# A gated graph network on 8 cores: first-segment products pass by pass, VectorE's order in that segment, and per-tile statistics for batch 0

## The chip, the cores and the metric

One Trainium2 chip, all 8 cores, one launch. Every core runs the same program on its own share of the batches (four of the 32). The metric is the device time of the slowest core in microseconds.

## What is computed

The reference, cut to what matters. `adj` is 256 x 256, `x` is 32 x 256 x 256, all float32; the biases and weights are inputs too.

```python
h = relu(layernorm(x))                      # over the last axis
for _ in range(3):
    a_in = a_out = einsum('nm,bmd->bnd', adj, h)
    av = concatenate([a_in, a_out], axis=-1)
    z = sigmoid(lin(av, w3) + lin(h, u3))
    r = sigmoid(lin(av, w4) + lin(h, u3))   # u3 in both
    hv = tanh(lin(av, w5) + lin(r * h, u5))
    h = (1.0 - z) * h + z * hv
out = x + h
```

Since both halves of `av` are the same, the two halves of W3, W4 and W5 are added first.

## The kernel before

**Work and segments.** A core's four batches are two groups of two (GB = 2). A batch has 256 rows, two tiles of 128 (NCH = 2), so a group has four tiles i = 0 to 3 (RB = 4). The three steps of the two groups alternate: segments s = 0 to 5, segment s is step s // 2 of group s % 2. While TensorE does one group's products, the other group's state is finished, transposed and bounced through memory.

**Split products.** Each matrix M is kept as two: `mat_hi`, M rounded by ScalarE, and `mat_lo`, M - mat_hi by VectorE. The state is split likewise: `nat_hi`, `nat_lo` for the rows as they lie (the aggregation's operand), `hT_hi`, `hT_lo` for the transposed state, `a_hi`, `a_lo` for the aggregate, `rh_hi`, `rh_lo` for r*h. A product takes three matmuls, hi*hi, lo*hi and hi*lo, which add up in PSUM (`triple`, L313 to L315).

**TensorE, segment 0.** 13 matmuls on a tile of ones (WARM_UPS) while nothing has landed. `turn(0, 0)` transposes batch 0; `first_aggregate(0)` multiplies with adj; then six more matmuls on ones (BRIDGE, L439), a wait for mat_lo of U3, `first_u3(0)`; the same for batch 1 without a bridge; then `r_product(0)` (W4), W5, W34 (the difference of W3 and W4, put on top of r's sum so as to make z) and U5. Then `turn(1, b)` and `aggregate_group(1)`, the second group's aggregation, and segment 1 begins with the U3 products, which wait for hT_lo of both batches of group 1 (`hT_split`).

**VectorE, segment 0.** Written out by hand at the end of its block: statistics of batch 0's tiles (bn_stats, L656), mean and variance (L662), variance plus eps (L667), normed (L681) once GpSimd has raised the variance to -0.5 (L296), nat_lo (L687), mat_lo of adj (L719), hT_lo of batch 0 (L701), the same for batch 1 with mat_lo of U3 between, then sums of halves (L707), hT_lo of batch 1, mat_lo of W4, a_lo (L724), mat_lo of W5, the sum of W3, `w_diff` (L713), biases, the second group's statistics, r*h (L731), mat_lo of U5, `neg_mean_rstd` (L673), rh_lo (L736), nat_lo of the second group in one instruction of 1024 columns (L694).

**ScalarE, segment 0.** In order: mat_hi of adj, nat_hi of batch 0 (L516), hT_hi of batch 0 (L536), mat_hi of U3, the same for batch 1, mat_hi of W4, a_hi (L547), mat_hi of W5, copies of the turned state (L542), mat_hi of W34, r, mat_hi of U5, rh_hi (L561), normed of the second group tile by tile (L522), its rounding in one instruction of 1024 columns (L529), z (L569), hv (L575), hT_hi of group 1. It waits for sources, so a rounding starts when its sum is done.

**VectorE behind hv.** delta = hv - h (L742), z * delta (L748), then in segment 1 the two hT_lo of group 1 (L701), then the rest of the state.

**The tail.** The last segment makes hv in natural layout, tile by tile: ScalarE's tanh (L646), VectorE's z_hv = z * hv (L878) and y_out = kept + z_hv (L873, `make_result`), and a store for each tile; `kept` comes from GpSimd (L306). SyncE issues tiles 0 to 2, ScalarE the last.

**How instructions wait.** Every instruction with a consumer raises a semaphore at its end, and every consumer waits for a count, on its own engine too. Each engine's instructions run in the order written, so one that waits holds what stands behind it.

## Time and profile before

| | us |
|---|---|
| runs of the kernel before | 122.62, 123.05, 133.85 (median 123.05) |
| the profiled execution | 121.99 |
| its span on the slowest core | 120.4 |
| spans of the 8 cores | 120.1 to 120.4 |
| TensorE busy | 112.7 (94%) |
| VectorE busy | 82.2 (68%) |
| ScalarE busy | 60.8 (51%) |
| GpSimd busy | 7.4 (6%) |

A time is the device time of the slowest core. The span is from the first to the last instruction in the profile, on core 5 here; the profiled execution's own time is what the span and the launch around it take. Starts are counted from the span's start. Two instructions of an engine overlap by their fill and drain, so their starts lie closer together than their durations.

### The profile page before, as it was taken

How to read it: one execution, taken by the hardware profiler on the slowest of the kernel's cores; microseconds unless marked ns; L12 is line 12 of the kernel's file. 1: busy time of each engine (PE TensorE's matmuls, PEld its weight loads, DVE VectorE, ACT ScalarE, POOL GpSimd, SP SyncE). 2: the span in 40 equal slices, each digit the busy share in tenths (PEclk: the TensorE clock that was granted, in tenths of full speed). 3: DMA queues.
4: the chain of work that ended last, by engine and by line, in shares of the span. 5: the costliest groups of instructions: out<-in, count | busy, mean ns of one | idle time of the engine just before them, and what ended most of it. 6: DMA issues, size and time to landing. Idle time of an engine off the chain costs nothing.

```text
span 120.4 us, 1950 instructions; the slowest of 8 cores (120.1 to 120.4 us)
## 1 busy us (share of the span) xinstructions
PE 112.7 (94%) x587; PEld 95.1 (79%) x587; DVE 82.2 (68%) x150; ACT 60.8 (51%) x100; POOL 7.4 (6%) x16
## 2 busy tenths in 40 slices
PE   4978989999999999999999999999999999999960
PEld 3756977888988888988888978888988889888960
DVE  0468799974999807988419698159787088846672
ACT  3152593599656547166373258272564561176050
POOL 4202000300000000000000000000000000000530
PEclk9999999999999999999999999999999999999997
DMA  2999900000004520025400107300225100255404
GB/s 68 156 276 311 315 10 8 0 3 0 0 0 178 124 52 0 0 87 141 113 7 5 63 29 180 79 0 0 87 101 143 25 0 0 90 144 118 170 21 163
DMA packets 9516, 9.83 MB, mean 82 GB/s; under 512 B 1185, under 2 KB 7073, under 8 KB 9506
## 3 DMA queue, kind: packets, MB, share of 16 engines
q1 hardware_dynamic: 9074, 9.45, 27.3%
q10 hardware_dynamic: 432, 0.26, 0.8%
q8 instruction: 5, 0.08, 0.3%
q14 instruction: 5, 0.04, 0.1%
HBM read 6.04 MB, written 3.67 MB: 81 GB/s over the span
## 4 chain that ended last, share of the span: by engine, by line
PE 82%; DVE 6%; issue 4%; DMA 2%; POOL 1%; ACT 1%; DVEq 1%; ACTq 0%; POOLq 0%
PE ps_r L313 14%; PE ps_r L315 14%; PE ps_r L314 14%; PE ps_h L314 9%; PE ps_h L315 9%; PE ps_h L313 9%; PE ps_a L313 4%; PE ps_a L314 4%; PE ps_a L315 4%; DMA x_in<-dram_x 2%; POOL rstd L296 1%; DVE stats L656 1%; DVE hT_lo L701 1%; DVE normed L681 1%; DVE nat_lo L687 1%
## 5 line engine op out<-in xcount | busy, mean ns | idle before, releaser
L313 PE MATMUL ps_r<-a_hi,mat_hi 128*128 128x512 f32 x48 | 19.1, 398 | 0.0
L315 PE MATMUL ps_r<-a_hi,mat_lo 128*128 128x512 f32 x48 | 19.0, 397 | 0.0
L314 PE MATMUL ps_r<-a_lo,mat_hi 128*128 128x512 f32 x48 | 19.0, 395 | 0.0
L775 DVE TENSOR_TENSOR nat_lo<-moved,nat_hi 128x512 fp32r<-128x512 f32 x8 | 5.2, 688 | 15.7 <-ACT nat_hi L589 15.7
L547 ACT ACTIVATE a_hi<-ps_a 128x512 fp32r<-128x512 f32 x12 | 7.1, 599 | 15.7 <-PE ps_a L315 15.6
L569 ACT ACTIVATE z<-ps_r,bias_z 128x512 f32<-128x512 f32 x12 | 8.2, 689 | 11.6 <-PE ps_r L315 11.6
L313 PE MATMUL ps_r<-hT_hi,mat_hi 128*128 128x512 f32 (+1 forms) x28 | 10.4, 373 | 1.1 <-DVE mat_lo L719 0.5
L313 PE MATMUL ps_a<-mat_hi,nat_hi 128*128 128x256 f32 x40 | 11.4, 284 | 0.0
L315 PE MATMUL ps_a<-mat_hi,nat_lo 128*128 128x256 f32 x40 | 11.3, 281 | 0.0
L314 PE MATMUL ps_a<-mat_lo,nat_hi 128*128 128x256 f32 x40 | 11.2, 281 | 0.0
L555 ACT ACTIVATE r<-ps_r,bias_r 128x512 f32<-128x512 f32 x12 | 8.2, 689 | 6.0 <-PE ps_r L315 6.0
L313 PEld LDWEIGHTS ps_r<-a_hi,mat_hi 128*128 128x128 f32 x48 | 9.0, 188 | 2.3 <-issue 0.3
L315 PEld LDWEIGHTS ps_r<-a_hi,mat_lo 128*128 128x128 f32 x48 | 9.0, 188 | 2.2
L314 PEld LDWEIGHTS ps_r<-a_lo,mat_hi 128*128 128x128 f32 x48 | 9.1, 189 | 2.1
L724 DVE TENSOR_TENSOR a_lo<-ps_a,a_hi 128x512 fp32r<-128x512 f32 x12 | 8.2, 689 | 3.3 <-ACT a_hi L547 3.3
L314 PE MATMUL ps_r<-hT_lo,mat_hi 128*128 128x512 f32 (+1 forms) x28 | 10.1, 362 | 0.0
L315 PE MATMUL ps_r<-hT_hi,mat_lo 128*128 128x512 f32 (+1 forms) x28 | 10.1, 362 | 0.0
L731 DVE TENSOR_TENSOR rh<-r,hT 128x512 f32<-128x512 f32 x12 | 8.1, 690 | 2.9 <-ACT r L555 2.8
L561 ACT ACTIVATE rh_hi<-rh 128x512 fp32r<-128x512 f32 x12 | 7.5, 634 | 2.6 <-DVE rh L731 2.3
L736 DVE TENSOR_TENSOR rh_lo<-rh,rh_hi 128x512 fp32r<-128x512 f32 x12 | 8.1, 690 | 0.8 <-ACT rh_hi L561 0.2
L306 POOL TENSOR_TENSOR kept<-x_in,zh_less_h 128x256 f32<-128x256 f32 x4 | 2.8, 735 | 88.4 <-DVE zh_less_h L863 88.4
L314 PE MATMUL ps_h<-a_lo,mat_hi 128*128 128x512 f32 x20 | 8.0, 398 | 0.0
(114 smaller groups left out, 247.6 us busy)
## 6 DMA issues: line engine op xcount, KB each, us to landing
bounce<-blocks SPq DMA_DIRECT2D x10, 256.0 KB, 2.0
moved<-bounce SPq DMA_DIRECT2D x38, 64.0 KB, 2.3
w_nat<-dram_w SPq DMA_DIRECT2D x3, 512.0 KB, 8.3
u_nat<-dram_u SPq DMA_DIRECT2D x2, 256.0 KB, 7.8
x_in<-dram_x SPq DMA_DIRECT2D x1, 512.0 KB, 9.2
dram_out<-y_out SPq DMA_DIRECT2D x1, 512.0 KB, 3.2
dram_out<-y_out SPq DMA_DIRECT2D x3, 128.0 KB, 2.0
x_in<-dram_x SPq DMA_DIRECT2D x2, 128.0 KB, 2.5
```

What stands on the lines that cost most here:

```text
L306: nc.gpsimd.tensor_tensor(kept[:, i], x_in[1][:, i], zh_less_h[:, i], ALU.subtract).then_inc(kept_ready, 1)
L313: pe.matmul(dst, st_hi, mv_hi, start=first, stop=False, skip_group_check=True)
L314: pe.matmul(dst, st_hi, mv_lo, start=False, stop=False, skip_group_check=True)
L315: return pe.matmul(dst, st_lo, mv_hi, start=False, stop=last, skip_group_check=True)
L547: nc.scalar.activation(a_hi[:, c, :], ps_a[:, c, :], ACT.Copy).then_inc(a_hi_ready, 1)
L555: nc.scalar.activation(r[:, o, :], ps_r[:, o, :], ACT.Sigmoid, bias=bias_r[:, o:o + 1]).then_inc(r_ready, 1)
L561: nc.scalar.activation(rh_hi[:, c, :], rh[:, c, :], ACT.Copy).then_inc(rh_hi_ready, 1)
L569: nc.scalar.activation(z[:, o, :], ps_r[:, o, :], ACT.Sigmoid, bias=bias_z[:, o:o + 1]).then_inc(z_ready, 1)
L724: nc.vector.tensor_tensor(a_lo[:, c, :], ps_a[:, c, :], bits(a_hi[:, c, :]), ALU.subtract).then_inc(a_split, 1)
L731: nc.vector.tensor_tensor(rh[:, c, :], r[:, c, :], hT[q][:, c, :], ALU.mult).then_inc(rh_ready, 1)
L736: nc.vector.tensor_tensor(rh_lo[:, c, :], rh[:, c, :], bits(rh_hi[:, c, :]), ALU.subtract).then_inc(rh_split, 1)
L775: nc.vector.tensor_tensor(chunk(nat_lo[q], k), moved_chunk(q, k), chunk(bits(nat_hi[q][:]), k), ALU.subtract).then_inc(nat_split, 1)
```

## The change

- TensorE: `first_aggregate` and `first_u3` go pass by pass: four hi*hi products first, waiting only for the hi parts, then the four with nat_lo or hT_lo, then the four with mat_lo. `r_product(0)` becomes `first_r`, hi*hi by chunk of the aggregate, then mat_lo and a_lo for each half of the output. The bridge is gone. The number of real products is the same.
- Batch 0: each tile has its own mean and variance, variance plus eps, and power.
- VectorE: hT_lo of batch 0 stands behind batch 1's variance; the sums of W5 and W3 stand behind a_lo.
- The second group's rounding and nat_lo are two instructions of 512 columns each, one for each batch, and ScalarE rounds batch 0 before it normalises batch 1.
- The tail: y_out of a tile directly behind its z_hv, no longer one tile later.

```diff
@@ -296,9 +295,10 @@
                 nc.gpsimd.tensor_tensor(rstd[q][:, part], var_eps[q][:, part], neg_half[:, part],
                                         ALU.pow).then_inc(rstd_ready, 1)
-            for b in range(GB):
-                inverse_root(0, batch(b), b + 1)
-            inverse_root(1, slice(0, RB), GB + 1)
+            for i in range(NCH):
+                inverse_root(0, slice(i, i + 1), i + 1)
+            inverse_root(0, batch(1), NCH + 1)
+            inverse_root(1, slice(0, RB), NCH + 2)
             for i in range(RB):
@@ -358,36 +358,62 @@
             def first_aggregate(b):
                 half = slice(b * N, (b + 1) * N)
+
+                def one_pass(nat, mat, first, stop):
+                    for c in range(KC):
+                        for m in range(NCH):
+                            mm = pe.matmul(ps_a[:, c, half], nat[0][:, b * NCH + m, c * P:(c + 1) * P],
+                                           mat[:, ADJ, m, :], start=first and b == 0 and m == 0,
+                                           stop=stop and m == NCH - 1, skip_group_check=True)
+                        if stop:
+                            mm.then_inc(agg_done, 1)
+
                 pe.wait_ge(mat_hi_ready, ADJ + 1)
-                for m in range(NCH):
-                    i = b * NCH + m
-
-                    pe.wait_ge(first_split, i + 1)
-                    for c in range(KC):
-                        cols = slice(c * P, (c + 1) * P)
-
-                        pe.matmul(ps_a[:, c, half], nat_hi[0][:, i, cols], mat_hi[:, ADJ, m, :],
-                                  start=i == 0, stop=False, skip_group_check=True)
-                        pe.matmul(ps_a[:, c, half], nat_lo[0][:, i, cols], mat_hi[:, ADJ, m, :],
-                                  start=False, stop=False, skip_group_check=True)
+                pe.wait_ge(first_hi_ready, (b + 1) * NCH)
+                one_pass(nat_hi, mat_hi, True, False)
+                pe.wait_ge(first_split, (b + 1) * NCH)
+                one_pass(nat_lo, mat_hi, False, False)
                 pe.wait_ge(mat_ready, ADJ + 1)
-                for c in range(KC):
-                    for m in range(NCH):
-                        mm = pe.matmul(ps_a[:, c, half], nat_hi[0][:, b * NCH + m, c * P:(c + 1) * P],
-                                       mat_lo[:, ADJ, m, :], start=False, stop=b == GB - 1 and m == NCH - 1,
-                                       skip_group_check=True)
-                    if b == GB - 1:
-                        mm.then_inc(agg_done, 1)
+                one_pass(nat_hi, mat_lo, False, b == GB - 1)
             def first_u3(b):
                 half = slice(b * N, (b + 1) * N)
+
+                def one_pass(mat, turned_state, first):
+                    for o in range(KC):
+                        for k in range(KC):
+                            pe.matmul(ps_r[:, o, half], mat[:, U3, k, o * P:(o + 1) * P],
+                                      turned_state[0][:, k, half], start=first and b == 0 and k == 0,
+                                      stop=False, skip_group_check=True)
+
+                pe.wait_ge(hT_hi_ready, b + 1)
+                pe.wait_ge(mat_hi_ready, U3 + 1)
+                one_pass(mat_hi, hT_hi, True)
                 pe.wait_ge(hT_split, b + 1)
+                one_pass(mat_hi, hT_lo, False)
+                pe.wait_ge(mat_ready, U3 + 1)
+                one_pass(mat_lo, hT_hi, False)
+
+            def first_r():
+
+                def one(o, k, mat, a, last):
+                    return pe.matmul(ps_r[:, o, :], mat[:, W4, k, o * P:(o + 1) * P], a[:, k, :],
+                                     start=False, stop=last, skip_group_check=True)
+
+                pe.wait_ge(mat_hi_ready, W4 + 1)
+                for k in range(KC):
+                    pe.wait_ge(a_hi_ready, k + 1)
+                    for o in range(KC):
+                        one(o, k, mat_hi, a_hi, False)
+                pe.wait_ge(mat_ready, W4 + 1)
                 for o in range(KC):
-                    cols = slice(o * P, (o + 1) * P)
                     for k in range(KC):
-                        triple(ps_r[:, o, half], mat_hi[:, U3, k, cols], mat_lo[:, U3, k, cols],
-                               hT_hi[0][:, k, half], hT_lo[0][:, k, half], b == 0 and k == 0, False)
+                        one(o, k, mat_lo, a_hi, False)
+                    for k in range(KC):
+                        pe.wait_ge(a_split, k + 1)
+                        mm = one(o, k, mat_hi, a_lo, k == KC - 1)
+                    mm.then_inc(r_pre_done, 1)
             def u3_product(s, o, k):
                 return product(ps_r, U3, o, hT_hi[s % GROUPS], hT_lo[s % GROUPS], k, k == 0, False)
@@ -435,15 +461,11 @@
             turn(0, 0)
             first_aggregate(0)
-            for _ in range(BRIDGE):
-                pe.matmul(ps_h[:, 0, :], ones[:, 0:P], ones[:], start=True, stop=True, skip_group_check=True)
-            pe.wait_ge(mat_ready, U3 + 1)
             first_u3(0)
             turn(0, 1)
             first_aggregate(1)
             first_u3(1)
-            pe.wait_ge(mat_ready, W4 + 1)
-            r_product(0)
+            first_r()
             pe.wait_ge(mat_ready, W5 + 1)
             hv_products(0, W5)
             pe.wait_ge(mat_ready, W34 + 1)
@@ -454,7 +476,7 @@
             for b in range(GB):
                 turn(1, b)
-            pe.wait_ge(second_split, 1)
+            pe.wait_ge(second_split, GB)
             aggregate_group(1)
             for s in range(1, SEGS):
...
-            def round_second():
-
-                for b in range(GB):
-                    act.wait_ge(normed_ready[1][b], NCH)
-                nc.scalar.activation(nat_hi[1][:], normed[1][:], ACT.Relu).then_inc(second_hi_ready, 1)
+            def round_second(b):
+
+                act.wait_ge(normed_ready[1][b], NCH)
+                nc.scalar.activation(nat_hi[1][:, batch(b)], normed[1][:, batch(b)],
+                                     ACT.Relu).then_inc(second_hi_ready, 1)
             def round_turned(q, batches):
@@ -610,9 +632,10 @@
             make_r(0)
             round_matrix(U5, loaded["u5"], 16)
             round_rh(0)
-            for i in range(RB):
-                normalise_second(i)
-            round_second()
+            for b in range(GB):
+                for i in range(RB)[batch(b)]:
+                    normalise_second(i)
+                round_second(b)
             make_z(0)
             make_hv(0)
...
             def normalise_first(b):
-                dve.wait_ge(rstd_ready, b + 1)
                 for i in range(RB)[batch(b)]:
+                    dve.wait_ge(rstd_ready, min(i, NCH) + 1)
                     nc.vector.tensor_scalar(normed[0][:, i], x_in[0][:, i], mean_var[0][:, i, 0:1],
                                             rstd[0][:, i:i + 1], ALU.subtract, ALU.mult).then_inc(normed_ready[0][b], 1)
...
-            def split_second():
-
-                dve.wait_ge(second_hi_ready, 1)
-                nc.vector.scalar_tensor_tensor(out=nat_lo[1][:], in0=normed[1][:], scalar=0.0,
-                                               in1=bits(nat_hi[1][:]), op0=ALU.max,
+            def split_second(b):
+
+                dve.wait_ge(second_hi_ready, b + 1)
+                nc.vector.scalar_tensor_tensor(out=nat_lo[1][:, batch(b)], in0=normed[1][:, batch(b)], scalar=0.0,
+                                               in1=bits(nat_hi[1][:, batch(b)]), op0=ALU.max,
                                                op1=ALU.subtract).then_inc(second_split, 1)
@@ -779,29 +802,29 @@
             for i in range(NCH):
                 dve.wait_ge(x0_loaded[i], 16)
                 statistics(0, slice(i, i + 1))
-            mean_variance(0, batch(0), 2)
-            variance_eps(0, batch(0), 1)
+                mean_variance(0, slice(i, i + 1), i + 1)
+                variance_eps(0, slice(i, i + 1), i + 1)
             normalise_first(0)
             split_first(0)
             split_first(1)
             split_matrix(ADJ)
-            split_turned(0, 0)
             dve.wait_ge(x0_loaded[2], 16)
             statistics(0, batch(1))
             mean_variance(0, batch(1), 3)
-            variance_eps(0, batch(1), 2)
+            variance_eps(0, batch(1), 3)
+            split_turned(0, 0)
             split_matrix(U3)
             normalise_first(1)
             split_first(2)
             split_first(3)
             sum_halves("w4")
-            sum_halves("w5")
             split_turned(0, 1)
             split_matrix(W4)
             split_a(0, 0)
             split_a(0, 1)
+            sum_halves("w5")
+            sum_halves("w3")
             split_matrix(W5)
-            sum_halves("w3")
             difference()
             dve.wait_ge(loaded["bias"], 16 * 2)
...
-            variance_eps(1, slice(0, RB), 3)
+            variance_eps(1, slice(0, RB), 4)
-            split_second()
+            for b in range(GB):
+                split_second(b)
@@ -876,9 +900,7 @@
                 dve.wait_ge(hv_nat_ready, i + 1)
                 nc.vector.tensor_tensor(z_hv[:, i], ps_z_nat(i), hv_nat[:, i], ALU.mult).then_inc(z_hv_ready, 1)
-                if i:
-                    make_result(i - 1)
-            make_result(RB - 1)
+                make_result(i)
 # ---- launch ----
```

VectorE, from the sum of W4 to w_diff in segment 0 (`mat_lo<-w5_sum` is the low part of W5, `hT_lo0` that of the turned state of batch 1). Before:

```order
L707 TENSOR_TENSOR w4_sum<-w4_nat 128x512
L707 TENSOR_TENSOR w5_sum<-w5_nat 128x512
L701 SCALAR_TENSOR_TENSOR hT_lo0<-ps_t,hT_hi0 128x2x256
L719 TENSOR_TENSOR mat_lo<-w4_sum,mat_hi 128x512
L724 TENSOR_TENSOR a_lo<-ps_a,a_hi 128x512 x2
L719 TENSOR_TENSOR mat_lo<-w5_sum,mat_hi 128x512
L707 TENSOR_TENSOR w3_sum<-w3_nat 128x512
L713 TENSOR_TENSOR w_diff<-w3_sum,w4_sum 128x512
```

VectorE, the same place of the kernel changed:

```order
L730 TENSOR_TENSOR w4_sum<-w4_nat 128x512
L724 SCALAR_TENSOR_TENSOR hT_lo0<-ps_t,hT_hi0 128x2x256
L742 TENSOR_TENSOR mat_lo<-w4_sum,mat_hi 128x512
L747 TENSOR_TENSOR a_lo<-ps_a,a_hi 128x512 x2
L730 TENSOR_TENSOR w5_sum<-w5_nat 128x512
L730 TENSOR_TENSOR w3_sum<-w3_nat 128x512
L742 TENSOR_TENSOR mat_lo<-w5_sum,mat_hi 128x512
L736 TENSOR_TENSOR w_diff<-w3_sum,w4_sum 128x512
```

The sum of W5 went from ahead of hT_lo to behind a_lo, and the sum of W3 from behind mat_lo of W5 to ahead of it.

ScalarE, from rh_hi of segment 0 to the turned state of the second group. Before:

```order
L561 ACTIVATE rh_hi<-rh 128x512 x2
L522 ACTIVATE normed1<-x_in1,neg_mean_rstd,rstd1 128x256 x4
L529 ACTIVATE nat_hi1<-normed1 128x1024
L569 ACTIVATE z<-ps_r,bias_z 128x512 x2
L575 ACTIVATE hv<-ps_h,bias_h 128x512 x2
L536 ACTIVATE hT_hi1<-ps_t 128x2x256 x2
```

ScalarE, the same place of the kernel changed:

```order
L583 ACTIVATE rh_hi<-rh 128x512 x2
L544 ACTIVATE normed1<-x_in1,neg_mean_rstd,rstd1 128x256 x2
L550 ACTIVATE nat_hi1<-normed1 128x512
L544 ACTIVATE normed1<-x_in1,neg_mean_rstd,rstd1 128x256 x2
L550 ACTIVATE nat_hi1<-normed1 128x512
L591 ACTIVATE z<-ps_r,bias_z 128x512 x2
L597 ACTIVATE hv<-ps_h,bias_h 128x512 x2
L558 ACTIVATE hT_hi1<-ps_t 128x2x256 x2
```

One rounding became two, the first of them between the two pairs of normed.

VectorE, the last tiles (`z_hv` the product, `y_out1` the result). Before:

```order
L863 SCALAR_TENSOR_TENSOR zh_less_h<-ps_t,moved1 128x256 x4
L878 TENSOR_TENSOR z_hv<-ps_t,hv_nat 128x256 x2
L873 TENSOR_TENSOR y_out1<-kept,z_hv 128x256
L878 TENSOR_TENSOR z_hv<-ps_t,hv_nat 128x256
L873 TENSOR_TENSOR y_out1<-kept,z_hv 128x256
L878 TENSOR_TENSOR z_hv<-ps_t,hv_nat 128x256
L873 TENSOR_TENSOR y_out1<-kept,z_hv 128x256 x2
```

VectorE, the same place of the kernel changed:

```order
L887 SCALAR_TENSOR_TENSOR zh_less_h<-ps_t,moved1 128x256 x4
L902 TENSOR_TENSOR z_hv<-ps_t,hv_nat 128x256
L897 TENSOR_TENSOR y_out1<-kept,z_hv 128x256
L902 TENSOR_TENSOR z_hv<-ps_t,hv_nat 128x256
L897 TENSOR_TENSOR y_out1<-kept,z_hv 128x256
L902 TENSOR_TENSOR z_hv<-ps_t,hv_nat 128x256
L897 TENSOR_TENSOR y_out1<-kept,z_hv 128x256
L902 TENSOR_TENSOR z_hv<-ps_t,hv_nat 128x256
L897 TENSOR_TENSOR y_out1<-kept,z_hv 128x256
```

Each result now stands directly behind the product that it reads.

## Rows read from the trace of the kernel before

**Rows 1.** Busy time by stretch, core 5: PE, PEld, DVE, ACT, POOL, PEclk, DMA share, GB/s

```profile
100.00:110.00 10.00, 10.00 (x60) 8.78 (x59) 7.17 (x12) 4.54 (x7) 0.00 (x0) 1.00 0.37 97
```

**Rows 2.** Timeline of TensorE, 0 to 40 us: start, us, operation, idle before

```profile
1.73 5.39 PE L431 MATMUL ps_h<-ones 128*128 128x512 f32 x13 [1.73 <-POOL ones L283]
...
8.41 0.36 PE L369 MATMUL ps_a<-mat_hi,nat_hi 128*128 128x256 f32 x1 [0.86 <-DVE nat_lo L687]
...
9.93 1.55 PE L439 MATMUL ps_h<-ones 128*128 128x512 f32 x6
11.98 0.35 PE L313 MATMUL ps_r<-hT_hi,mat_hi 128*128 128x256 f32 x1 [0.50 <-DVE mat_lo L719]
...
16.13 0.36 PE L313 MATMUL ps_r<-hT_hi,mat_hi 128*128 128x256 f32 x1 [0.48 <-DVE hT_lo L701]
...
26.07 0.39 PE L313 MATMUL ps_h<-rh_hi,mat_hi 128*128 128x512 f32 x1
...
32.51 0.28 PE L315 MATMUL ps_a<-mat_hi,nat_lo 128*128 128x256 f32 x1
32.87 0.47 PE L313 MATMUL ps_r<-hT_hi,mat_hi 128*128 128x512 f32 x1
```

**Rows 3.** Timeline of ScalarE, 0 to 45 us

```profile
6.79 0.63 ACT L511 ACTIVATE mat_hi<-adj_nat 128x512 fp32r<-128x512 f32 x1 [3.44 <-DMA adj_nat<-dram_adj_t]
...
14.88 0.63 ACT L511 ACTIVATE mat_hi<-w_sum 128x512 fp32r<-128x512 f32 x1
...
24.85 2.08 ACT L522 ACTIVATE normed<-x_in,neg_mean_rstd,rstd 128x256 f32<-128x256 f32 x4
27.02 1.06 ACT L529 ACTIVATE nat_hi<-normed 128x1024 fp32r<-128x1024 f32 x1
27.99 1.25 ACT L569 ACTIVATE z<-ps_r,bias_z 128x512 f32<-128x512 f32 x2
29.12 1.27 ACT L575 ACTIVATE hv<-ps_h,bias_h 128x512 f32<-128x512 f32 x2
```

**Rows 4.** Timeline of VectorE, 0 to 25 us

```profile
6.12 0.74 DVE L681 TENSOR_SCALAR normed<-x_in,mean_var,rstd 128x256 f32<-128x256 f32 x2 [0.97 <-POOL rstd L296]
...
9.12 0.69 DVE L701 SCALAR_TENSOR_TENSOR hT_lo<-ps_t,hT_hi 128x512 fp32r<-128x512 f32 x1
...
11.03 0.69 DVE L719 TENSOR_TENSOR mat_lo<-u_nat,mat_hi 128x512 fp32r<-128x512 f32 x1
12.39 0.74 DVE L681 TENSOR_SCALAR normed<-x_in,mean_var,rstd 128x256 f32<-128x256 f32 x2 [0.67 <-POOL rstd L296]
...
14.10 1.29 DVE L707 TENSOR_TENSOR w_sum<-w_nat 128x512 f32<-128x512 f32 x2
...
15.90 0.68 DVE L719 TENSOR_TENSOR mat_lo<-w_sum,mat_hi 128x512 fp32r<-128x512 f32 x1
...
19.16 0.69 DVE L713 TENSOR_TENSOR w_diff<-w_sum 128x512 f32<-128x512 f32 x1 [0.17 <-DVE w_sum L707]
...
24.55 0.15 DVE L673 SCALAR_TENSOR_TENSOR neg_mean_rstd<-mean_var,rstd 128x4 f32<-128x4 f32 x1
```

**Rows 5.** Timeline of GpSimd: the power of batch 1

```profile
11.24 1.04 POOL L296 TENSOR_TENSOR rstd<-var_eps,neg_half 128x2 f32<-128x2 f32 x1 [5.23 <-DVE var_eps L667]
```

**Rows 6.** Timeline of VectorE behind hv of segment 0, 29 to 33 us

```profile
29.92 0.69 DVE L742 TENSOR_TENSOR delta<-hv,hT 128x512 f32<-128x512 f32 x1 [0.51 <-ACT hv L575]
30.71 0.69 DVE L748 TENSOR_TENSOR delta<-z,delta 128x512 f32<-128x512 f32 x1
31.32 1.28 DVE L701 SCALAR_TENSOR_TENSOR hT_lo<-ps_t,hT_hi 128x512 fp32r<-128x512 f32 x2
```

**Rows 7.** Timeline of VectorE in the tail, 114 to 119 us

```profile
114.83 0.42 DVE L878 TENSOR_TENSOR z_hv<-ps_t,hv_nat 128x256 f32<-128x256 f32 x1 [1.30 <-ACT hv_nat L646]
...
116.98 0.42 DVE L878 TENSOR_TENSOR z_hv<-ps_t,hv_nat 128x256 f32<-128x256 f32 x1
117.32 0.75 DVE L873 TENSOR_TENSOR y_out<-kept,z_hv 128x256 f32<-128x256 f32 x2
```

More of the change, by code:

```diff
@@ L19 @@
 WARM_UPS = 13
-BRIDGE = 6
 ADJ, U3, W4, W5, W34, U5 = range(6)
@@ L520, in normalise_second @@
                 act.wait_ge(neg_mean_rstd_ready, 1)
-                act.wait_ge(rstd_ready, GB + 1)
+                act.wait_ge(rstd_ready, NCH + 2)
                 nc.scalar.activation(normed[1][:, i], x_in[1][:, i], ACT.Identity, bias=neg_mean_rstd[:, i:i + 1],
                                      scale=rstd[1][:, i:i + 1]).then_inc(normed_ready[1][i // NCH], 1)
-            def round_second():
-                for b in range(GB):
-                    act.wait_ge(normed_ready[1][b], NCH)
-                nc.scalar.activation(nat_hi[1][:], normed[1][:], ACT.Relu).then_inc(second_hi_ready, 1)
+            def round_second(b):
+                act.wait_ge(normed_ready[1][b], NCH)
+                nc.scalar.activation(nat_hi[1][:, batch(b)], normed[1][:, batch(b)],
+                                     ACT.Relu).then_inc(second_hi_ready, 1)
             def round_turned(q, batches):
@@ L670, in negate_mean @@
             def negate_mean():
-                dve.wait_ge(rstd_ready, GB + 1)
+                dve.wait_ge(rstd_ready, NCH + 2)
                 nc.vector.scalar_tensor_tensor(out=neg_mean_rstd[:], in0=mean_var[1][:, :, 0], scalar=-1.0,
```

## The prediction

> **What bounds the kernel now.** I read the view by stages first. From 100 to 110 us TensorE is busy for 10.00 of 10.00 us while VectorE and ScalarE have room [rows 1]; the stretches before it back to 40 us read the same. In a kernel like that nothing done to another engine counts, unless TensorE waits for it. So the second view was TensorE's timeline, for its pauses. The reader sees four before 17 us: 0.86 us until nat_lo, six products on a tile of ones (the bridge, 1.55 us, worth nothing to the result), 0.50 us until mat_lo of U3, and 0.48 us until hT_lo [rows 2]. After that there is one seam: the second group's aggregation issues its last product at 32.51 us, and the U3 products of segment 1 start at 32.87 us. From there to the tail the stream has no hole. The third view was the timelines of VectorE and ScalarE, to see who is just in time for that seam.
>
> **The ceiling.** All that can be won on TensorE before 17 us is the bridge and the pauses: 0.86 + 1.55 + 0.50 + 0.48 = 3.4 us less what can't go. The first pause can't go: adj lands at 6.79 us, ScalarE rounds it and then the first tile, and only then is there anything to multiply [rows 3]. It shrinks by about 0.2 us, since the first pass needs nat_hi and no longer nat_lo.
>
> **Per-tile statistics.** normed of batch 0 ends at 6.86 us (6.12 + 0.74), while ScalarE is occupied with adj until about 7.4 us [rows 3, 4] (it starts the first tile's rounding 0.54 us behind 6.79). Two powers of one column in place of one of two columns are not in the trace. From one side, they cost nothing: a power of two columns took 1.04 us at 11.24 us [rows 5], and one column should take no more. From the other, if each takes that 1.04 us one after the other, normed's second tile ends near 7.4 us, and its consumer reads at about 7.7 us. Both ends are hidden by adj. I take 0; the range keeps 0 to 0.3 us for cores where adj lands sooner.
>
> **VectorE's order, first part.** hT_lo of batch 0 stood ahead of batch 1's statistics; it now stands behind the variance. Its place is worth one pitch, 0.60 us (two sums of 0.69 us take 1.29 us, so they start 0.60 apart). So the power moves from 11.24 to 10.64 and normed of batch 1 from 12.39 to 11.79 [rows 4, 5]. hT_lo and mat_lo of U3 now fill the wait for the power: 10.43, 11.03, free at 11.63. That is a lead of 0.60 us.
>
> **TensorE in the first segment.** Passes of four 256-column products at 0.12 us: hi 8.25 to 8.8, lo to 9.3, mat_lo of adj (VectorE ends it near 9.2) to 9.95. U3 hi waits for its rounding and starts near 10.2; lo at 11.3; mat_lo at 11.95, done 12.45. Turn and three passes of batch 1: nat_hi at 13.2, done 14.75. U3 of batch 1 until 16.2, R of 12 products at 0.234 us until 19.0. The W4 products then end at 19.0 instead of 20.45 us. So TensorE is 1.3 to 1.45 us early there. The number is large, but it is worth only what the next waits leave of it.
>
> **VectorE's order, second part.** sum of W5 went from ahead of hT_lo to behind a_lo. The lead of 0.60 us has to pass through here.
> - sum of W4 13.50 to 14.19. ScalarE starts its rounding 0.09 us later, 14.28, and takes 0.63 us: 14.91 [rows 3].
> - VectorE does hT_lo at 14.10 and is free at 14.70, but mat_lo of W4 can start only at 15.00: idle 0.30 us. Before, the second sum covered it.
> - a_lo twice, 15.60 and 16.20. sum of W5 16.80 to 17.49; its rounding 17.58 to 18.21; sum of W3 17.40, free at 18.00; mat_lo of W5 at 18.30: idle 0.30 us again.
> - w_diff 18.90 instead of 19.16 [rows 4]. It waited for the sum of W3 just ahead of it, 0.86 us from start to start where the pitch is 0.60; with mat_lo of W5 between them these 0.26 us go. Lead: 0.60 - 0.30 - 0.30 + 0.26 = 0.26 us.
> From there VectorE has no idle time until 24.55 us, so the small neg_mean_rstd starts at 24.29, and normed of the second group on ScalarE at 24.59 instead of 24.85 [rows 3, 4]. rh_lo likewise: the U5 products start near 25.2 instead of 26.07 us [rows 2]; TensorE's 1.3 us have become 0.87 us.
>
> **ScalarE's split rounding.** Before, four normed (2.08 us) and one rounding of 1024 columns, z at 27.99: 3.14 us from the first normed [rows 3]. Now two normed (four take 2.08 us at a pitch of 0.50, so the second ends 1.09 us after the first starts), 0.09 us of wait, a rounding of 512 columns (pitch 0.54), two normed, 0.09 us, again 0.54: 1.18 + 0.54 + 1.18 + 0.54 = 3.44 us. So z starts at 24.59 + 3.44 = 28.03 us, 0.03 us later than before. hv follows z in the same queue (29.12 to 29.15), and delta follows hv, then zdelta, then the two hT_lo [rows 3, 6]. TensorE ends the aggregation near 31.95 us and then waits for hT_lo until about 32.9 us. Expected gain at the seam: -0.03 us. This is where everything won ahead of it goes.
>
> A page bears on this split. The Trainium skill, "VectorE: DVE Perf Modes", section on the TRN2 errata, says that VectorE and ScalarE pay a fixed latency for each instruction, so that many small tiles pay it often; with its ScalarE row of 224 cycles at 1.2 GHz the second instruction would cost an estimated 0.19 us. The sum goes by the rows, whose 0.30 us hold the second instruction and a wait of 0.09 us.
>
> **The tail.** Before, VectorE does z_hv(i), then result(i-1): no instruction waits for the one in front. They start 0.34 us apart (116.98, 117.32), and z_hv is paced by TensorE's 0.72 us. The last result runs from 117.66 to 118.07 [rows 7]. Now result(i) waits for z_hv(i). Two rows show what such a wait costs: zdelta, with one semaphore, starts 0.10 us behind delta's end (0.79 apart, 0.69 long) [rows 6]; w_diff, with two, starts 0.17 us behind the sum's end [rows 4]. result has two semaphores, so I take 0.17 and keep 0.10 as the other end. A tile then costs z_hv 0.42 + 0.17 and result 0.34: 0.93 us, above 0.72. From 114.83: z_hv at 115.76, 116.69, 117.62, the last result at 118.21 instead of 117.66: +0.55 us. By the other end (0.86 a tile) it is 117.93: +0.27 us. The stores' issues lie further apart, which could bring the last landing 0.1 us nearer at best.
>
> **Sum.** Profiled execution 121.99 us (span 120.4 plus 1.6 around it), +0.03 at the seam, +0.55 at the tail: 122.6 us. The three times shown are 122.62, 123.05 and 133.85; beside the profiled one, 122.62 is the middle of the lower three. On that, +0.6 gives 123.2 us. A measurement of this kernel can tell about 2% (2.5 us) from no change, so I forecast no change.
>
> **Rivals.**
> - *The lead is carried.* If VectorE does not stand idle for those two 0.30 us (rounding sooner in place) and the split costs only the second instruction's 0.1 us, the seam moves by 0.60 + 0.26 - 0.10 = 0.76 us, the tail takes 0.55: -0.2 us, 122.4. For: hT_lo and hv are a chain, each starting as soon as the one ahead is done. Against: the first sum to the rounding's end is 0.63 + 0.09 + 0.69 in the rows. 25%.
> - *The tail gains instead of losing.* If a wait within VectorE costs nothing, result(i) starts 0.34 us behind z_hv(i), the last at 117.32 instead of 117.66: -0.34, in all -0.3 us, 122.3. Against it stand both pairs above, 0.79 and 0.86 us apart where the pitch is 0.60 [rows 4, 6]. 7%. The Trainium skill, "VectorE: DVE Perf Modes", section "The DRAIN you can't avoid", says that a semaphore behind each of eight copies cost nothing extra; read as a rule for waits, it leads here, and the trace disagrees with that reading by 0.19 to 0.26 us a pair.
> - *TensorE's clock falls (slower).* Thirteen warm-up products took 5.39 us, 0.41 each; the six of the bridge 0.23 each [rows 2]: the levels 1.2 and 2.4 GHz. Without the bridge, pauses of about 0.25, 0.55 and 0.2 us follow one another between 9.9 and 12.7 us. If the clock drops at 10 us for half of the 48 products that follow up to 16.2 us, they take twice 0.12: +2.9 us. The lead of 1.3 us covers part: +1.6, with the tail +2.2, 124.8 us. It decides once more than 1.3 us of work run at the low level. Against: the pause of 0.86 us in the same stretch did nothing to the speed of the products behind it. 6%. The Trainium skill, "TensorE: Matmul & The Clock Gate", section on HAM oscillation, tells of streams that fall back in pauses, which is this rival's mechanism; no row here shows it.
> - *The change doesn't do what it says*: the passes still wait where they waited. Then the seam is the same too, and the time +0.6 us; only the trace tells it.
>
> **How the numbers follow.** Forecast 0.58 (own range 122.3 to 123.7: the tail's two ends, and the base between 121.99 and 123.05), lead carried 0.25, tail gains 0.07, clock 0.06, others 0.04. The range 121.9 to 124.4 reaches down to the rivals at -0.3 us on a low base (121.99), and up to a small part of the clock's case. Faster by over 2% would take 2.5 us; even a lead of 1.45 us wholly carried is 1.2%: 0.02. Slower by over 2%: the worst of the clock, 0.04. Within: 0.94.
>
> **What would show it.** In the profile after: normed of batch 1 at 11.8 us, no bridge, the W4 products done at 19.0; idle 0.3 us ahead of mat_lo of W4 and of W5; w_diff near 18.9; z at 28.0; a pause of TensorE of about 0.9 us ahead of 32.9 us, ended by hT_lo; z_hv to z_hv 0.86 to 0.93 us in the tail. I am wrong if the U3 products of segment 1 start before 32.4 us, if the products of 8 to 17 us take 0.2 us each, or if the last z_hv and the last result start less than 0.5 us apart.

## The result and the profile after

The changed kernel takes 123.2 us (median of 19 runs) against 122.85 us: a ratio of 1.004, with an interval of 1.0024 to 1.0057. By the medians that is 0.35 us slower, by the ratio 0.5 us (0.3 to 0.7 us), and no change at 2%. Ratios, here and below, compare only executions in the faster of two states that the chip shows, so they can differ a little from the ratio of the medians. The forecast was 123.2 us.

The page of the changed kernel, busy time of each engine, its slowest core being core 1:

```profile
span 121.9 us, 1958 instructions; the slowest of 8 cores (119.9 to 121.9 us)
PE 111.8 (92%) x581; PEld 93.7 (77%) x581; DVE 82.8 (68%) x152; ACT 60.7 (50%) x101; POOL 7.5 (6%) x17
```

The cores lie 2.0 us apart, where the kernel before had them within 0.3 us. On the slowest core most of it is in the first row of ScalarE's timeline, core 1:

```profile
7.83 0.63 ACT L533 ACTIVATE mat_hi<-adj_nat 128x512 fp32r<-128x512 f32 x1 [4.49 <-DMA adj_nat<-dram_adj_t]
...
25.51 1.09 ACT L544 ACTIVATE normed<-x_in,neg_mean_rstd,rstd 128x256 f32<-128x256 f32 x2
26.69 0.63 ACT L550 ACTIVATE nat_hi<-normed 128x512 fp32r<-128x512 f32 x1
27.23 1.08 ACT L544 ACTIVATE normed<-x_in,neg_mean_rstd,rstd 128x256 f32<-128x256 f32 x2
28.40 0.63 ACT L550 ACTIVATE nat_hi<-normed 128x512 fp32r<-128x512 f32 x1
28.93 1.25 ACT L591 ACTIVATE z<-ps_r,bias_z 128x512 f32<-128x512 f32 x2
```

adj is rounded at 7.83 us here and between 5.24 and 7.44 us on the other cores; before, at 6.79 us on the core shown [rows 3]. On cores where adj comes late, everything behind it follows at a fixed distance, so times from here on are counted from that rounding, on such cores. The profiled executions are not typical ones: this one took 123.62 us, 0.4 above its kernel's median, and that of the kernel before 121.99 us, 0.9 below.

The rest of ScalarE's rows is the split rounding: 28.93 - 25.51 = 3.42 us from the first normed to z (3.44 us on core 5), 3.14 before.

TensorE's timeline, core 1:

```profile
9.22 0.71 PE L365 MATMUL ps_a<-mat_hi,nat_hi 128*128 128x256 f32 x4 [1.50 <-ACT nat_hi L538]
...
12.31 0.70 PE L386 MATMUL ps_r<-hT_lo,mat_hi 128*128 128x256 f32 x4 [0.73 <-DVE hT_lo L724]
...
20.05 0.47 PE L313 MATMUL ps_h<-a_hi,mat_hi 128*128 128x512 f32 x1
...
26.10 0.47 PE L313 MATMUL ps_h<-rh_hi,mat_hi 128*128 128x512 f32 x1 [0.20 <-DVE rh_lo L759]
...
30.08 0.36 PE L313 MATMUL ps_a<-mat_hi,nat_hi 128*128 128x256 f32 x1
...
33.81 0.47 PE L313 MATMUL ps_r<-hT_hi,mat_hi 128*128 128x512 f32 x1 [0.62 <-DVE hT_lo L724]
```

W5 starts 12.2 us behind adj's rounding instead of 13.7: TensorE is 1.4 us ahead. At U5 it is 1.0 us ahead (18.27 instead of 19.28). The second group's aggregation starts at 30.08 us, 0.26 us behind the end of the second nat_lo (29.13 + 0.69, in the next rows), and here TensorE is only 0.6 us ahead (22.25 us behind adj instead of 22.88). At the seam it pauses 0.62 us for hT_lo, and U3 of segment 1 starts 33.81 - 7.83 = 25.98 us behind adj, where 32.87 - 6.79 = 26.08 stood before [rows 2, 3]. Of 1.4 us, 0.1 is left.

VectorE's timeline, core 1:

```profile
11.47 0.69 DVE L724 SCALAR_TENSOR_TENSOR hT_lo<-ps_t,hT_hi 128x512 fp32r<-128x512 f32 x1
12.08 0.68 DVE L742 TENSOR_TENSOR mat_lo<-u_nat,mat_hi 128x512 fp32r<-128x512 f32 x1
12.68 0.73 DVE L704 TENSOR_SCALAR normed<-x_in,mean_var,rstd 128x256 f32<-128x256 f32 x2
...
15.89 0.69 DVE L742 TENSOR_TENSOR mat_lo<-w_sum,mat_hi 128x512 fp32r<-128x512 f32 x1 [0.23 <-ACT mat_hi L533]
...
19.21 0.69 DVE L742 TENSOR_TENSOR mat_lo<-w_sum,mat_hi 128x512 fp32r<-128x512 f32 x1 [0.23 <-ACT mat_hi L533]
19.82 0.68 DVE L736 TENSOR_TENSOR w_diff<-w_sum 128x512 f32<-128x512 f32 x1
...
29.13 0.69 DVE L717 SCALAR_TENSOR_TENSOR nat_lo<-normed,nat_hi 128x512 fp32r<-128x512 f32 x1 [1.01 <-ACT nat_hi L550]
...
32.27 1.28 DVE L724 SCALAR_TENSOR_TENSOR hT_lo<-ps_t,hT_hi 128x512 fp32r<-128x512 f32 x2
...
117.53 0.42 DVE L902 TENSOR_TENSOR z_hv<-ps_t,hv_nat 128x256 f32<-128x256 f32 x1
118.12 0.43 DVE L897 TENSOR_TENSOR y_out<-kept,z_hv 128x256 f32<-128x256 f32 x1 [0.17 <-DVE z_hv L902]
118.47 0.42 DVE L902 TENSOR_TENSOR z_hv<-ps_t,hv_nat 128x256 f32<-128x256 f32 x1
119.06 0.42 DVE L897 TENSOR_TENSOR y_out<-kept,z_hv 128x256 f32<-128x256 f32 x1 [0.17 <-DVE z_hv L902]
```

normed of batch 1 follows mat_lo of U3 with no wait for the power. Then come the two waits for ScalarE's rounding, each marked 0.23 us: the mark counts from the end of the instruction before, whose last 0.08 us would have lain beside the next, so over the pitch each costs 0.31 us. Without a wait the pitch is 0.60 us, and with it mat_lo of W5 and w_diff come late by two of them. The tail shows the wait of every result for its own product: 0.94 us from z_hv to z_hv, not 0.72, with the mark of 0.17 us on each result.

Counted from adj's rounding, us (late-adj cores):

| | before | predicted | after |
|---|---|---|---|
| normed of batch 1 | 5.60 | 5.00 | 4.84 |
| w_diff | 12.37 | 12.11 | 11.99 |
| z | 21.20 | 21.24 | 21.10 |
| U3 of segment 1 (the seam) | 26.08 | 26.11 | 25.98 |
| seam to the first z_hv | 81.96 | 81.96 | 81.84 |
| first z_hv to the last result's end | 3.25 | 3.80 | 3.82 |

The predicted column is the text's times less 6.79. The account: -0.10 at the seam, -0.12 in the stream, +0.57 in the tail make +0.35 us. That is the difference of the medians, and it lies inside the ratio's interval of 0.3 to 0.7 us. What it lacks to the ratio's 0.5 us isn't clear of the noise.

Two cores have a longer tail still, 4.16 us on core 5 and 4.09 us on core 6. VectorE and GpSimd, core 5:

```profile
115.86 0.77 DVE L897 TENSOR_TENSOR y_out<-kept,z_hv 128x256 f32<-128x256 f32 x1 [0.17 <-DVE z_hv L902]
```

```profile
113.51 2.83 POOL L306 TENSOR_TENSOR kept<-x_in,zh_less_h 128x256 f32<-128x256 f32 x4 [88.96 <-DVE zh_less_h L887]
```

The first result takes 0.77 us there and 0.69 us on core 6, where the later ones take 0.42 us. It starts before GpSimd has finished the last `kept` (113.51 + 2.83 = 116.34 us). In the new order the first result starts 0.60 us behind the first z_hv, in the old one 1.06 us behind, so it can meet GpSimd's work more often. The prediction had no such term.

### The profile page after: what moved, and what is told of

The parts are those of the page before. It is cut to its first block, busy times and chain, and to the rows that moved or that the text cites. A ratio compares the mean times of both kernels' runs of the same rounds, so it can differ in the third digit from the quotient of the medians.

```text
span 121.9 us, 1958 instructions; the slowest of 8 cores (119.9 to 121.9 us)
## 1 busy us (share of the span) xinstructions
PE 111.8 (92%) x581; PEld 93.7 (77%) x581; DVE 82.8 (68%) x152; ACT 60.7 (50%) x101; POOL 7.5 (6%) x17
## 4 chain that ended last, share of the span: by engine, by line
PE 68%; DVE 13%; issue 6%; DMA 5%; ACT 2%; POOLq 1%; POOL 1%; SPq 1%; DVEq 0%; ACTq 0%
PE ps_r L313 12%; PE ps_r L314 12%; PE ps_r L315 12%; PE ps_h L313 8%; PE ps_h L314 7%; PE ps_h L315 7%; DMA adj_nat<-dram_adj_t 5%; PE ps_a L314 3%; PE ps_a L315 3%; PE ps_a L313 3%; DVE mat_lo L742 2%; DVE stats L679 2%; DVE w_sum L730 1%; ACT mat_hi L533 1%; DVE z_hv L902 1%
## 5 line engine op out<-in xcount | busy, mean ns | idle before, releaser
L314 PE MATMUL ps_r<-a_lo,mat_hi 128*128 128x512 f32 x44 | 17.4, 397 | 0.0
L315 PE MATMUL ps_r<-a_hi,mat_lo 128*128 128x512 f32 x44 | 17.4, 396 | 0.0
L313 PE MATMUL ps_r<-a_hi,mat_hi 128*128 128x512 f32 x44 | 17.4, 396 | 0.0
L315 PEld LDWEIGHTS ps_r<-a_hi,mat_lo 128*128 128x128 f32 x44 | 8.3, 188 | 2.0
L313 PEld LDWEIGHTS ps_r<-a_hi,mat_hi 128*128 128x128 f32 x44 | 8.3, 188 | 2.0
L314 PEld LDWEIGHTS ps_r<-a_lo,mat_hi 128*128 128x128 f32 x44 | 8.3, 188 | 2.0
L313 PE MATMUL ps_r<-hT_hi,mat_hi 128*128 128x512 f32 x20 | 8.0, 400 | 0.6 <-DVE hT_lo L724 0.6
L313 PE MATMUL ps_h<-rh_hi,mat_hi 128*128 128x512 f32 x20 | 8.0, 401 | 0.2 <-DVE rh_lo L759 0.2
L313 PE MATMUL ps_h<-a_hi,mat_hi 128*128 128x512 f32 x20 | 8.0, 400 | 0.0
L314 PE MATMUL ps_h<-rh_lo,mat_hi 128*128 128x512 f32 x20 | 7.9, 397 | 0.0
```

The lines of the kernel that those rows point to most:

```text
L313: pe.matmul(dst, st_hi, mv_hi, start=first, stop=False, skip_group_check=True)
L314: pe.matmul(dst, st_hi, mv_lo, start=False, stop=False, skip_group_check=True)
L315: return pe.matmul(dst, st_lo, mv_hi, start=False, stop=last, skip_group_check=True)
```

## The experiments

"Seam", "stretch" (seam to first z_hv) and "tail" are the three last rows of the table; seams are those of cores where adj comes late. Every ratio is against the kernel before.

**The tail.** e1_old_tail is the changed kernel with before's tail; e2_new_tail is the kernel before with that one edit, the other way round.

```diff
-                make_result(i)
+                if i:
+                    make_result(i - 1)
+            make_result(RB - 1)
```

> The changed kernel with the tail's order of before (a result one tile later). My theory: the wait of each result for its own product costs 0.93 - 0.72 us a tile, so the tail is 0.55 us shorter than in the changed kernel, the z_hv start 0.72 us apart again, and the seam stays where the change left it (U3 products of segment 1 about 26.0 us behind the start of adj's rounding, 26.1 in the kernel before). In all 0.1 us below the kernel before, ratio about 0.999. Rival (the loss lies in the first segment, in the pauses or the clock without the bridge): the ratio stays at 1.004.

> The kernel before with nothing but the tail's new order. My theory: +0.55 us, ratio about 1.0045; z_hv to z_hv 0.93 us. Rival (the tail is hidden behind the stores, whose issues now lie further apart): ratio 1.000 to 1.001 with the last result later but the last landing at the same distance from z_hv's start.

e1: 0.9994 (0.9969 to 1.0018), seam 25.98, tail 3.25 us on six cores and 3.41 and 3.60 on two. e2: 1.0063 (1.0036 to 1.009), seam 26.06, tail 3.82 us on four cores and 3.90 to 4.32 on the other four. In the longer tails the first result takes 0.50 to 0.92 us beside GpSimd's `kept`. The same place in e1, VectorE of core 5:

```profile
115.42 0.42 DVE L902 TENSOR_TENSOR z_hv<-ps_t,hv_nat 128x256 f32<-128x256 f32 x1
115.76 0.42 DVE L897 TENSOR_TENSOR y_out<-kept,z_hv 128x256 f32<-128x256 f32 x1
116.13 0.42 DVE L902 TENSOR_TENSOR z_hv<-ps_t,hv_nat 128x256 f32<-128x256 f32 x1
116.47 0.75 DVE L897 TENSOR_TENSOR y_out<-kept,z_hv 128x256 f32<-128x256 f32 x2
```

No result waits. The tail's edit alone makes the kernel slower, and without it the change can't be told from before.

**The split rounding.** e3_one_rounding is e1 with one rounding and one nat_lo of 1024 columns for the second group.

```diff
-                for i in range(RB)[batch(b)]:
-                    normalise_second(i)
-                round_second(b)
+            for i in range(RB):
+                normalise_second(i)
+            round_second()
```

> The first kernel of this call and also the second group's rounding and nat_lo in one instruction each, as before. My theory: z starts 3.14 us behind the first normed instead of 3.44, so the seam moves 0.3 us forward; U3 of segment 1 about 25.7 us behind adj's rounding; ratio about 0.996 to 0.997. Rival (TensorE is the one that is late at the seam, waiting for nat_lo of the second group, which comes later in one piece): no more than 0.1 us, ratio 0.998 to 0.999.

0.9984 (0.9961 to 1.0007); the seam is 25.68 to 25.71. The split costs 0.30 us at the seam, as the working had it. The ratio alone couldn't say so: the interval is wider than the effect.

**The lead carried.** e4_lead_carried is e3 with the sum of W5 between hT_lo and mat_lo of W4.

```diff
             split_turned(0, 1)
+            sum_halves("w5")
             split_matrix(W4)
             split_a(0, 0)
             split_a(0, 1)
-            sum_halves("w5")
             sum_halves("w3")
```

> The third kernel of this call and also the sum of W5 in VectorE's wait for mat_hi of W4 (behind hT_lo, ahead of mat_lo of W4). My theory: both idles of 0.23 us ahead of mat_lo go and the lead of 0.6 us arrives whole: w_diff and z 0.45 us earlier than in the third kernel, U3 of segment 1 about 25.2 to 25.3 us behind adj's rounding, ratio about 0.992 to 0.993. Rival (once VectorE is early, mat_lo of W4 comes too late for TensorE or W3's sum stands in the way): ratio 0.996 as in the third kernel.

0.9935 (0.9912 to 0.9958). VectorE of core 6:

```profile
14.61 0.68 DVE L729 TENSOR_TENSOR w_sum<-w_nat 128x512 f32<-128x512 f32 x1
15.21 0.68 DVE L741 TENSOR_TENSOR mat_lo<-w_sum,mat_hi 128x512 fp32r<-128x512 f32 x1
...
17.01 0.68 DVE L729 TENSOR_TENSOR w_sum<-w_nat 128x512 f32<-128x512 f32 x1
17.61 0.68 DVE L741 TENSOR_TENSOR mat_lo<-w_sum,mat_hi 128x512 fp32r<-128x512 f32 x1
18.21 0.68 DVE L735 TENSOR_TENSOR w_diff<-w_sum 128x512 f32<-128x512 f32 x1
```

Both waits are gone, w_diff starts 11.35 us behind adj, and the seam is 25.05. The gain over e3 is 0.63 us, not the 0.45 expected: two times 0.31, the pitch, where the expectation added the two marks of 0.23.

**TensorE's passes.** e5_old_products is e1, and e6_old_products is e4, both with the product order of before, bridge included.

```diff
-            first_r()
+            pe.wait_ge(mat_ready, W4 + 1)
+            r_product(0)
...
+            for _ in range(BRIDGE):
+                pe.matmul(ps_h[:, 0, :], ones[:, 0:P], ones[:], start=True, stop=True, skip_group_check=True)
+            pe.wait_ge(mat_ready, U3 + 1)
```

(and the bodies of `first_aggregate` and `first_u3` as they were)

> e1 (the changed kernel, tail as before) with TensorE's order of before: threes, bridge, r_product. My theory: without the passes the turn of batch 1 comes late and VectorE waits about 0.85 us for hT_hi, as seen in e6; its sums of W5 and W3 stand behind a_lo, so w_diff comes 12.6 us behind adj's rounding (11.99 in e1) and the seam at 26.6 us (25.98 in e1, 26.06 before); ratio about 1.003 to 1.005. Rival (the passes are worth nothing in this kernel, since TensorE waits at the seam anyway): 25.98 and 0.999 as in e1.

> e4's VectorE and ScalarE orders with TensorE's order of before: products in threes, bridge, r_product. My theory: the passes are what lets TensorE be early enough to take VectorE's lead. With the old order the turn of batch 1 stays near 6.7 us behind adj's rounding, hT_lo of batch 1 starts 0.45 us sooner than in the kernel before and no more, so the seam (U3 of segment 1) lies 25.6 to 25.7 us behind adj's rounding, against 25.05 in e4 and 26.06 before; ratio about 0.996 to 0.997. Rival (the passes do nothing, VectorE's lead alone carries): 25.05 and 0.9935 as in e4. Second rival (the bridge and the denser products keep TensorE's clock up): products of 8 to 17 us faster than e4's 0.12 us, ratio below 0.993.

e5: 1.003 (1.0006 to 1.0055), seam 26.59 to 26.63: as expected, without the passes the seam is 0.6 us later than in e1. e6: 0.9979 (0.994 to 1.0018), seam 25.98, against 25.05 in e4: 0.93 us, where 0.55 to 0.65 was expected. The reason in e6, VectorE and ScalarE of core 3:

```profile
13.23 0.68 DVE L708 TENSOR_TENSOR w_sum<-w_nat 128x512 f32<-128x512 f32 x1
14.77 0.69 DVE L702 SCALAR_TENSOR_TENSOR hT_lo<-ps_t,hT_hi 128x512 fp32r<-128x512 f32 x1 [0.85 <-ACT hT_hi L537]
```

```profile
14.07 0.60 ACT L537 ACTIVATE hT_hi<-ps_t 128x512 fp32r<-128x512 f32 x1 [1.29 <-PE ps_t L355]
```

ScalarE waits for the transpose, which stands behind U3 in TensorE's queue, and VectorE waits for ScalarE. In e5 w_diff is late by 0.61 us (12.60), as the seam is. The turn starts 6.69 us behind adj in e6 and 5.62 in e4. The bridge itself delays nothing in e5 and e6, since behind it TensorE stands idle for another 0.50 us, until mat_lo of U3 is there. So the passes pay through `turn(0, 1)`, which they let come sooner, and so through VectorE's chain; while hT_lo is what the seam waits for, TensorE's own lead doesn't reach it.

**The turned state first.** e7_turned_first is e4 with the second group's hT_hi ahead of hv on ScalarE and its hT_lo ahead of delta on VectorE.

```diff
             make_z(0)
+            round_turned(1, range(GB))
             make_hv(0)
...
+            for b in range(GB):
+                split_turned(1, b)
             for s in range(1, SEGS):
```

> e4 with the second group's hT_hi ahead of hv on ScalarE and its hT_lo ahead of delta on VectorE. My theory: hT_lo waits for hv only by its place in the two queues. Moved ahead it ends before TensorE's aggregation does, the chain hv, delta, zdelta, hT_lo leaves the path, and what is left is TensorE itself and nat_lo of the second group: U3 of segment 1 0.1 to 0.4 us sooner than in e4 (24.65 to 24.95 us behind adj's rounding), ratio 0.990 to 0.993. hv and the new state come 1.1 us later; nothing waits for them for 4 us. Rival (nat_lo of the second group, 1.2 us in one piece, is what TensorE waits for in e4 already): within 0.05 us of e4. Second rival (the later state delays the transfers of segment 2): ratio above 0.9945.

0.9887 (0.9842 to 0.9931), 121.61 us; the seam is 24.79 and TensorE no longer pauses there, core 5:

```profile
31.13 0.28 PE L315 MATMUL ps_a<-mat_hi,nat_lo 128*128 128x256 f32 x1
31.24 0.39 PE L313 MATMUL ps_r<-hT_hi,mat_hi 128*128 128x512 f32 x1
```

**Shared statistics.** e8_shared_statistics is e4 without the statistics of each tile.

```diff
-                mean_variance(0, slice(i, i + 1), i + 1)
-                variance_eps(0, slice(i, i + 1), i + 1)
+            mean_variance(0, batch(0), 2)
+            variance_eps(0, batch(0), 1)
```

> e4 without the per-tile statistics: batch 0's two tiles share mean and variance, variance plus eps and power, as before. My theory: on cores where adj lands late nothing changes (U3 of segment 1 at 25.05 us behind adj's rounding in both); on those where it lands early, the shared power lets nat_lo's second tile come up to 0.2 us sooner or later; ratio within 0.001 of e4. Rival (per-tile statistics bring normed forward where adj is early, as the first normed starts 0.3 us sooner): this kernel up to 0.3 us slower than e4, ratio 0.996.

0.9916 (0.9877 to 0.9955), seam 25.03 to 25.07. Per-tile statistics are worth nothing at the seam. But the stretch is 81.93 to 81.96 us here and 81.82 to 81.85 in e4: they are worth 0.11 us behind it.

**adj on a queue of its own.** e9_adj_own_queue is e7 with adj's load issued by ScalarE at the start, and no longer by SyncE behind x.

```diff
-            sp.dma_start(adj_nat[:], adj_t).then_inc(loaded["adj"], 16)
+            act.dma_start(adj_nat[:], adj_t).then_inc(loaded["adj"], 16)
```

> e7 with adj's transfer issued by ScalarE at its start, beside SyncE's first tile of x, and no longer third in SyncE's queue. My theory: on the slowest core the time is set by adj's landing (its rounding starts at 5.2 to 7.8 us, and everything behind follows at a fixed distance). Issued 0.9 us earlier it lands 0.4 to 0.9 us earlier; normed of batch 0 (6.1 to 7.1 us) then becomes the bound, so 0.2 to 0.7 us come off the slowest core, ratio 0.985 to 0.990. Rival (the transfers share the same engines and memory, and adj only takes from the tiles of x what it gains): the statistics start later by as much, ratio as e7's within 0.002.

1.0004 (0.9961 to 1.0046), slower than both the theory and the rival had it: the gain of e7 is lost. ScalarE and VectorE, core 5:

```profile
4.83 0.63 ACT L532 ACTIVATE mat_hi<-adj_nat 128x512 fp32r<-128x512 f32 x1 [1.49 <-DMA adj_nat<-dram_adj_t]
6.78 0.42 ACT L537 ACTIVATE nat_hi<-normed 128x256 fp32r<-128x256 f32 x1 [1.31 <-DVE normed L702]
```

```profile
4.42 0.43 DVE L677 BATCH_NORM_STATS2 stats<-x_in 128x6 f32<-128x256 f32 x1 [4.42 <-DMA x_in<-dram_x]
```

adj is there sooner, but x's tiles land later (the statistics start at 4.3 to 5.9 us, before that at 3.5 to 4.6), and now the tiles are what is waited for.

**hT_lo of batch 0 back.** e10_turned_low_first is e1 with that instruction ahead of batch 1's statistics again.

```diff
             split_matrix(ADJ)
+            split_turned(0, 0)
...
-            split_turned(0, 0)
             split_matrix(U3)
```

> e1 with hT_lo of batch 0 back ahead of batch 1's statistics. My theory: normed of batch 1 then waits for the power again (5.6 us behind adj's rounding, 4.84 in e1), everything behind follows, the seam lies at 26.7 us and the ratio is 1.004 to 1.006. The power takes 1.04 us as in the kernel before if it is VectorE's mat_lo of U3 beside it that stretches it, and 0.70 us if something else in the change made it short.

1.0058 (1.003 to 1.0086), normed of batch 1 at 5.59, seam 26.73: its place is worth 0.75 us, 0.60 of pitch and 0.15 of something else. GpSimd and VectorE of e10, core 5:

```profile
11.00 1.05 POOL L295 TENSOR_TENSOR rstd<-var_eps,neg_half 128x2 f32<-128x2 f32 x1 [4.54 <-DVE var_eps L690]
```

```profile
10.79 0.69 DVE L742 TENSOR_TENSOR mat_lo<-u_nat,mat_hi 128x512 fp32r<-128x512 f32 x1
12.16 0.73 DVE L704 TENSOR_SCALAR normed<-x_in,mean_var,rstd 128x256 f32<-128x256 f32 x2 [0.67 <-POOL rstd L295]
```

The changed kernel, core 5:

```profile
11.28 0.70 POOL L295 TENSOR_TENSOR rstd<-var_eps,neg_half 128x2 f32<-128x2 f32 x1 [4.67 <-DVE var_eps L690]
```

```profile
11.08 0.69 DVE L724 SCALAR_TENSOR_TENSOR hT_lo<-ps_t,hT_hi 128x512 fp32r<-128x512 f32 x1
11.69 0.68 DVE L742 TENSOR_TENSOR mat_lo<-u_nat,mat_hi 128x512 fp32r<-128x512 f32 x1
```

The same power takes 1.05 us beside mat_lo and 0.70 us beside hT_lo. The kernel before has a third case, the power of batch 0, for which VectorE stands waiting; GpSimd, core 5:

```profile
5.31 0.71 POOL L296 TENSOR_TENSOR rstd<-var_eps,neg_half 128x2 f32<-128x2 f32 x1 [2.83 <-DVE var_eps L667]
```

So 0.70 us is what the power of two columns takes undisturbed, and over all runs and cores it is 0.70 to 0.71 us in these two cases and 1.04 to 1.09 us beside mat_lo.

**Both at once, and the best version.** e11_turned_first_two is e7 with the split rounding; e12_a_low_sooner is e11 with a_lo of segment 1 ahead of the state's work.

```diff
                 make_zdelta(s - 1, 0)
+                if s == 1:
+                    split_a(1, 0)
                 make_delta(s - 1, 1)
                 make_state(s - 1, 0)
                 make_zdelta(s - 1, 1)
                 if s == 1:
-                    split_a(1, 0)
+                    split_a(1, 1)
```

> e7 with the second group's rounding and nat_lo split in two, as in the change. My theory: in e7 ScalarE's chain no longer sets the seam, but nat_lo of the second group in one piece of 1.2 us does, so the split now pays: TensorE's aggregation starts up to 0.25 us sooner and U3 of segment 1 lies 24.55 to 24.7 us behind adj's rounding (24.79 in e7); ratio about 0.001 to 0.002 below e7's. Rival (hT_lo, 0.3 us later by the second instruction and its wait, becomes the last): 24.8 to 25.1, ratio as e7's or above.

> e11 with the two a_lo of segment 1 sooner on VectorE: the first behind zdelta of chunk 0, the second ahead of the first transposition. In e11 the seam lay at 24.53 us, but the stretch from there to the first z_hv was 82.41 us and no longer 81.84: TensorE paused twice in segment 1's R products, until a_lo came. My theory: with a_lo sooner these pauses go, the stretch is 81.85 again, and the ratio is 0.986 to 0.988. Rival (the pauses move on to the next consumer, since the state comes 0.6 to 1.2 us later): the stretch stays above 82.2 us and the ratio at e11's 0.9895.

e11: 0.9895 (0.9865 to 0.9924), not below e7's 0.9887 as expected. The seam is 24.53 to 24.57, but the stretch grew to 82.41 us; core 0:

```profile
36.22 0.47 PE L313 MATMUL ps_r<-a_hi,mat_hi 128*128 128x512 f32 x1 [0.15 <-DVE a_lo L746]
```

TensorE reached segment 1 before a_lo did. e12 moves a_lo: 0.9867 (0.9844 to 0.9889), 121.18 us, seam 24.55, stretch 81.75 us on seven cores. It has the lowest ratio here, 1.7% below the changed kernel's, though its interval overlaps e7's.

## Why the prediction came out as it did

- *Per-tile statistics, 0.* Right at the seam: e8 shows no difference there. In the stretch behind it they are worth 0.11 us, by a way that stays open.
- *VectorE's order, first part, a lead of 0.60 us.* Mis-sized. The step took 1.04 us for the power, and so had normed at 5.00 behind adj; it came at 4.84, bound by mat_lo of U3, since the power took 0.70 us. The lead was 0.76 us. e10 gives the cause: what VectorE runs beside the power. The reading that a power of two columns takes 1.04 us came from one of two rows of the same trace; the other, batch 0's, has 0.71 us.
- *TensorE 1.3 to 1.45 us early in the first segment.* Right (12.22 us to W5 against 12.2 predicted), as was the sentence that only the next waits decide its worth. What the text didn't see is that without the passes VectorE's lead would not arrive: e5 and e6 price them at 0.6 and 0.9 us at the seam. Nor did it have TensorE wait for nat_lo: it let the second group's aggregation end near 31.95 us, 25.16 us behind adj, where its last product ends at 25.35, and so forecast a pause of 0.9 us where 0.62 is marked. That moved nothing, since hT_lo came later still.
- *VectorE's order, second part.* Right in mechanism and size: two idles of 0.31 us over the pitch. e4 takes them away and wins 0.63 us.
- *The split rounding, 0.30 us.* Right to within 0.02; e3 isolates it.
- *The seam, +0.03 us.* It came out as -0.10, nearly all of the difference from the power.
- *The tail, +0.55 us.* Right on six cores: 0.57, by the end taken (0.17 us a wait). On the other two GpSimd's `kept` adds 0.3 us, a term that the sum lacks. The lower end (0.10) is out, and so is the rival in which the tail gains. The Trainium skill, "VectorE: DVE Perf Modes", section "The DRAIN you can't avoid", read as a rule for waits, had stood behind that rival; the marks of 0.17 us on the results disagree with that reading.
- *The stretch between seam and tail, 0.* It shrank by 0.12 us, which no step had; e8 puts it down to the per-tile statistics.
- *The clock.* Stretches of the changed kernel, core 1 (columns as in rows 1):

```profile
7.00:13.00 6.00, 3.46 (x23) 2.92 (x24) 4.07 (x12) 2.25 (x5) 0.70 (x1) 1.00 0.95 299
13.00:17.00 4.00, 3.99 (x33) 3.77 (x33) 3.48 (x8) 2.95 (x6) 0.00 (x0) 1.00 0.47 173
```

The granted clock is 1.00 (2.4 GHz) on both sides of pauses of 1.50 and 0.73 us, and the products of 256 columns start 0.12 us apart behind both (but for the first two, 0.20), as before, and not 0.2 us each as the prediction's sign of being wrong had it. Without the bridge the clock didn't fall.
- *The lead carried.* Not in this kernel, where the two idles stand. e4 shows that it needs one line moved.

That the total of 123.2 us is the measured one to the digit is luck. The forecast added 0.58 us to a base of 122.62 us; the kernel before measured 122.85, 0.23 above that base, and the change cost 0.35 us by the medians (0.3 to 0.7 by the ratio), since the seam came out 0.13 and the stretch 0.12 us better than forecast. Among the expectations, e4 and e6 missed the size by 0.2 to 0.4 us at the seam, e9 the sign, and e11 the ratio, through the wait for a_lo.

## What to carry to other kernels

Where one engine is early by a microsecond and a chain across two others sets the next seam, follow the chain: two idles of 0.3 us on VectorE cost as much here (0.63 us, e4) as the whole pass order on TensorE was worth (0.62 us, e5). A wait for the instruction directly ahead on the same engine costs 0.10 us (one semaphore) to 0.17 us (two) beyond its end and the overlap as well, so keep one independent instruction between producer and consumer. Read a wait's mark as idle from the last end; the loss is the distance between starts less the pitch. Before a duration goes into a sum, look for every row of that instruction in the trace, and at what ran beside each.
